# Attention's product with V: eight heads a visit on four column strips instead of four heads on two

## What was changed

`weigh_v` is called in slots 4, 6, 8 and 10 for eight heads, which fill all four strips of b_ct; first one head of every strip, then the other. pT has four buffers, two of them in the arena `late`. To make room there, xn takes the home of xe and ob that of res, and the waits that guard these homes are changed.

```diff
+HALVES = GS * KT
+PTS = 4
...
-        raw, xe, xn, h, z, hb = (late_view(GS, D) for _ in range(6))
+        raw, xe, h, z, hb = (late_view(GS, D) for _ in range(5))
+        xn = xe
...
-        pT = early_view(2, 4, SEQ)
+        pT_early, pT_late = early_view(2, 4, SEQ), late_view(2, 4, SEQ)
+        pT = [pT_early[:, 0], pT_early[:, 1], pT_late[:, 0], pT_late[:, 1]]
...
-        ob = late_view(GS, D)
+        ob = res
...
                         if later(f):
-                            act.wait_ge(out_ready, at(f - 1, 1, 1))
+                            act.wait_ge(out_sent, at(f - 1, 16, 16))
                         act.wait_ge(h1_ready, at(f, 1, 1))
                         act.activation(res[:], h1[:], ACT.Copy).then_inc(res_ready, 1)
...
                     if later(g):
-                        dve.wait_ge(normed1, at(g - 1, GS, GS))
+                        dve.wait_ge(scaled1, at(g - 1, 1, 1))
...
-                if q >= 2:
-                    dve.wait_ge(pv_done, at(a, STEPS, q - 1))
+                if q >= PTS:
+                    dve.wait_ge(pv_done, at(a, HALVES, (q - PTS) // 2 + 1))
                 elif later(a):
-                    dve.wait_ge(pv_done, at(a - 1, STEPS, STEPS + q - 1))
-                dve.tensor_copy(pT[:, q % 2].rearrange("p j n -> p (j n)"), b_pt[:]).then_inc(pT_ready, 1)
+                    dve.wait_ge(pv_done, at(a - 1, HALVES, (STEPS - PTS + q) // 2 + 1))
+                dve.tensor_copy(pT[q % PTS].rearrange("p j n -> p (j n)"), b_pt[:]).then_inc(pT_ready, 1)
...
-                        if later(c):
-                            dve.wait_ge(out_sent, at(c - 1, 16, 16))
                         dve.tensor_tensor(ob.rearrange("p s d -> p (s d)"), b_y[:], res.rearrange("p s d -> p (s d)"),
                                           ALU.add).then_inc(out_ready, 1)
...
-            def weigh_v(a, q):
-                s, c = divmod(q, QUADS)
-                t = c // 2
-                pe.wait_ge(pT_ready, at(a, STEPS, q + 1))
-                if q == 0:
+            def weigh_v(a, half):
+                s, t = divmod(half, KT)
+                pe.wait_ge(pT_ready, at(a, STEPS, 2 * half + 2))
+                if half == 0:
                     pe.wait_ge(vpad_ready, at(a, 2, 2))
 
                     if later(a):
                         pe.wait_ge(vs_ready, at(a - 1, 1, 1))
-                for j in (0, 2, 1, 3):
-                    hd = 4 * c + j
-                    r = hd % HT // 2 * 2 * DK
-                    m = pe.matmul(b_ct[r:r + 2 * DK, D * s + SEQ * t:D * s + SEQ * t + SEQ], vpad[:, s, hd, :],
-                                  pT[:, q % 2, j, :], start=(j % 2 == 0), stop=(j % 2 == 1))
+                for o in range(2):
+                    for strip in range(4):
+                        c, j = divmod(2 * strip + o, 4)
+                        r = 2 * DK * strip
+                        m = pe.matmul(b_ct[r:r + 2 * DK, D * s + SEQ * t:D * s + SEQ * t + SEQ],
+                                      vpad[:, s, HT * t + 2 * strip + o, :], pT[(2 * half + c) % PTS][:, j, :],
+                                      start=(o == 0), stop=(o == 1))
                 m.then_inc(pv_done, 1)
...
-                    if a is not None and 3 <= t < 3 + STEPS and t != 9:
-                        weigh_v(a, t - 3)
+                    if a is not None and t in (4, 6, 8, 10):
+                        weigh_v(a, (t - 4) // 2)
...
-                    if a is not None and t == 9:
-                        weigh_v(a, t - 3)
```

More of the change, by code:

```diff
@@ L511, in step @@
                     if a is not None and t == 10:
-                        act.wait_ge(pv_done, at(a, STEPS, STEPS))
+                        act.wait_ge(pv_done, at(a, HALVES, HALVES))
                         if later(a):
@@ L547, in step @@
                         if later(e):
-                            act.wait_ge(pv_done, at(e - 1, STEPS, STEPS))
+                            act.wait_ge(pv_done, at(e - 1, HALVES, HALVES))
                         for o in range(2):
```

## What the kernel has to compute

```python
attn = jax.nn.softmax(scores, axis=-1) + jnp.float32(1e-09)
ctx = jnp.einsum('bhqk,bkhd->bqhd', attn, v).reshape(B, S, D_MODEL)
return ctx @ Wo.T + bo
```

## The kernel as it stood

| | |
|---|---|
| time, median of 3 runs | 3471.71 us (3470.62 to 3474.3) |
| span of the profiled execution | 3467.7 us |
| PE busy, matmul | 3155.3 us (91%) |
| PE busy, weight load | 2726.1 us (79%) |
| DVE busy | 2576.5 us (74%) |
| ACT busy | 1796.8 us (52%) |
| POOL busy | 1447.6 us (42%) |

### One profiled run, no edit

The page is one execution under the profiler, slowest core; times in us unless marked ns, Lnnn a source line. Parts: engine busy times, 40 slices in busy tenths (PEclk is TensorE's granted clock), DMA queues, the critical chain, the costliest instruction groups (busy, mean ns, idle before and its releaser), DMA issues.

```text
span 3467.7 us, 79516 instructions
## 1 busy us (share of the span) xinstructions
PE 3155.3 (91%) x25344; PEld 2726.1 (79%) x25344; DVE 2576.5 (74%) x5948; ACT 1796.8 (52%) x6982; POOL 1447.6 (42%) x1939
## 2 busy tenths in 40 slices
PE   0008999999999999999999999999999999999998
PEld 0006888888888888888888888888888888888887
DVE  8976777777777777777777777777777777777764
ACT  1004555555555555555555555555555555555553
POOL 3012444444444444444444444444444444444433
PEclk9999999999999999999999999999999999999999
DMA  8631011101110111011101110111011101110110
GB/s 295 239 134 25 20 23 26 23 20 23 25 24 20 23 26 23 20 23 26 23 20 23 26 24 20 23 25 24 20 23 24 25 20 23 23 26 20 23 20 10
DMA packets 115652, 130.11 MB, mean 38 GB/s; under 512 B 13404, under 2 KB 103660, under 8 KB 115204
## 3 DMA queue, kind: packets, MB, share of 16 engines
q1 hardware_dynamic: 99488, 101.84, 12.8%
q0 software_dynamic: 6144, 16.79, 1.7%
q10 hardware_dynamic: 9572, 5.91, 0.6%
HBM read 74.15 MB, written 16.78 MB: 26 GB/s over the span
## 4 chain that ended last, share of the span: by engine, by line
PE 90%; DVE 5%; issue 3%; DMA 1%; POOL 0%; ACT 0%; SPq 0%; DVEq 0%; POOLq 0%
PE b_g L848 11%; PE b_g L850 9%; PE b_g L849 8%; PE b_ct L896 8%; PE b_pt L881 6%; PE b_s L850 5%; PE b_s L849 5%; PE b_s L848 5%; PE b_y L848 4%; PE b_y L849 4%; PE b_y L850 4%; PE b_s L867 4%; DVE lows L561 3%; PE b_m L1017 2%; PE b_m L848 2%
## 5 line engine op out<-in xcount | busy, mean ns | idle before, releaser
L449 ACT ACTIVATE early<-b_s,nm 128x128 f32<-128x128 f32 x2048 | 723.4, 366 | 405.1 <-DVE nm L643 394.5
L368 POOL TENSOR_TENSOR hh_lo<-late,hh_hi 128x256 fp32r<-128x256 f32 x640 | 471.6, 737 | 740.1 <-ACT hh_hi L462 734.3
L848 PE MATMUL b_g<-z2T_hi,gu_w_hi 128*128 128x256 f32 x2560 | 773.1, 302 | 0.0
L850 PE MATMUL b_g<-z2T_hi,gu_w_lo 128*128 128x256 f32 x2560 | 715.9, 280 | 0.0
L849 PE MATMUL b_g<-z2T_lo,gu_w_hi 128*128 128x256 f32 x2560 | 714.6, 279 | 0.0
L364 POOL TENSOR_TENSOR late<-late 128x256 f32<-128x256 f32 x512 | 391.7, 765 | 697.3 <-ACT late L529 369.0
L687 DVE SCALAR_TENSOR_TENSOR late<-late,b_g 128x256 f32<-128x256 f32 x640 | 268.4, 419 | 422.4 <-ACT late L537 410.1
L848 PEld LDWEIGHTS b_g<-z2T_hi,gu_w_hi 128*128 128x128 f32 x2560 | 483.0, 189 | 87.8 <-issue 62.6
L849 PEld LDWEIGHTS b_g<-z2T_lo,gu_w_hi 128*128 128x128 f32 x2560 | 484.0, 189 | 0.0
L850 PEld LDWEIGHTS b_g<-z2T_hi,gu_w_lo 128*128 128x128 f32 x2560 | 483.3, 189 | 0.0
L643 DVE TENSOR_REDUCE nm<-b_s 128x4 f32<-128x512 f32 x512 | 351.2, 686 | 91.9 <-PE b_s L850 91.7
(11 more groups left out here) (147 smaller groups left out, 7154.8 us busy)
## 6 DMA issues: line engine op xcount, KB each, us to landing
early<-in_table SPq DMA_DIRECT2D x58, 866.5 KB, 4.3
kbd<-early SPq DMA_DIRECT2D x512, 64.0 KB, 2.5
out<-late SPq DMA_DIRECT2D x64, 256.0 KB, 2.1
late<-in_table,gi POOLq DMA_INDIRECT x128, 2.9
late<-in_down ACTq DMA_DIRECT2D x1, 1024.0 KB
late<-in_gate ACTq DMA_DIRECT2D x2, 512.0 KB
late<-in_up ACTq DMA_DIRECT2D x2, 512.0 KB
late<-in_wq ACTq DMA_DIRECT2D x1, 256.0 KB
```

Source lines behind the costliest of these rows:

```text
L368: pool.tensor_tensor(hh[1][:, u % HBUF, :], hw[:, u % 2, :], hh[0][:, u % HBUF, :].bitcast(F32), ALU.subtract).then_inc(h_lo, 1)
L449: act.activation(pr[:, q % PRS, j, :], b_s[q % 2][:, SEQ * j:SEQ * j + SEQ], ACT.Exp, bias=nm[:, q, j:j + 1], accum_out=sm[:, s, hd:hd + 1 ...
L848: pe.matmul(dst, lhs[0], rhs[0], start=start, stop=False, **kw)
L850: return pe.matmul(dst, lhs[1], rhs[0], start=False, stop=stop, **kw)
```

## Measured

The edit saved 3.3% of the run time.

The kernel with the change takes 3356.6 us (median of 4 runs, 3354.79 to 3358.59); measured beside it, the kernel before takes 3473.01 us (4 runs). The ratio is 0.9669, with a 95% interval of 0.9655 to 0.9683: 116 us, or 3.3%, less.

A forecast was written before the change was run, and what follows sets the result against it. The prediction took TensorE to bound the kernel. From 3472 us it subtracted 156 us, made of 146 us for vanished visits and 10 us for switching, giving 3316 us, with a range of 3292 to 3435 us.

The forecast's parts named there:

- Four strips at once: Product with V on TensorE: four strips stream side by side, sixteen records need four beats, a visit stays about 0.57 us.
- The shared homes and the four buffers are off the path: Shared homes are reused after their last reader; with four buffers, copies of transposed P never wait for a same-slot visit.
- Each visit that vanishes saves 0.57 us and some switching: Product with V on TensorE: half of 512 visits vanish, 256 x 0.57 = 146 us, plus 10 us of switching cost.
- waits before a visit: Visits on TensorE: waits do not move ahead; each visit needs the copy of transposed P that the preceding transposition needs.
- VectorE has room for a shorter loop: VectorE, busy at 74%, has room for a loop that is 5% shorter.
- only two records stream at once: Chief rival, visits on TensorE: eight beats, 1.01 us a visit, 33 us saved in all, 3439 us; no separate chance given.
- they get in each other's way: Rival, visits on TensorE: records go one by one, 1.89 us a visit, 192 us more, 3664 us; slower had 0.06.

## Looking back

### Why the prediction was right, and what its sum had wrong

The prediction was that TensorE sets the time, that four column strips stream side by side as two had done, that a visit of eight heads (one call of `weigh_v`) therefore stays at 0.57 us, and that half of 512 visits vanish: 146 us, and 10 us of switching between kinds of work, for 3316 us. The kernel took 3356.6 us against 3473.0 us, 116 us less where 156 us were forecast.

*Four strips at once: right, and the main cause.* In the trace after, four records start every 0.11 us (a beat) where two did, and a visit of sixteen records takes 0.58 us, one of eight took 0.57 us. With the same four visits held on two strips, part of the heads overwriting the others, a visit took 1.00 us and the kernel 3453.0 us, against 3354.4 us on four strips in the same order and 3470 us for the kernel before: 99 of 116 us are gone, about 12 of them, by the traces, because TensorE ran at half clock behind more turns of the loop (11 of 13, against 3). With the four strips but still eight visits it took 3407.7 us, a gain of 62 us, with 9 such turns against 2 in the kernel before, about 11 us. So the strips are the main cause: four strips are worth 62 us with eight visits and 99 us with four, and fewer visits 17 us on two strips and 51 us on four. Together they save 37 us more than one by one (116 against 62 and 17 us). Filling and draining does not explain that, since by counts of beats and visits the two savings would simply add up. By the lengths of the slots (a slot is one of the 13 parts of a turn of the software pipeline), 0.33 us a group or 21 us of it lie outside the slots of the visits, mostly where the two kernels with one change alone ran more often at half clock; 0.21 us or 13 us are what a shorter visit in slot 9 does not save, because TensorE waits there for ScalarE.

*The shared homes and the four buffers are off the path: right.* Alone in the kernel before they gave 3472.2 us, a ratio of 1.0002 (0.9992 to 1.0012).

*Each visit that vanishes saves 0.57 us and some switching: the step that failed.* The prediction multiplied one duration by 256 and added 10 us for switching. Three of the four removed visits of a group stood behind a transposition and were worth 0.62 to 0.76 us by the lengths of slots 3, 5 and 7, 2.12 us together, or 136 us in 64 groups: more than the 0.61 us each that the sum gave them, 117 us. The price of switching was too small: 2.12 - 3 x 0.57 = 0.41 us a group, 26 us where 10 were given. Behind a transposition alone a visit's first weight load sat idle for 0.17 us, 64.1 us in 384 visits before and 32.2 us in 192 after. The fourth, in slot 9, was worth nothing. It lay between the transposition of the routing weights and their broadcast, which needs ScalarE's copy; before, 0.75 us with the visit, after, 0.74 us with nothing, 0.47 us of it a wait. The trace before shows this visit filling the gap; the prediction spoke of waits before a visit and did not ask what a visit hides behind it. With the third visit put back in slot 9 the kernel took 3308.8 us, 48 us less, and the wait, 29.8 us in all, was down to 0.5 us. The two errors have opposite signs and partly cancel, so that the forecast came as near as it did is in part luck.

*VectorE has room for a shorter loop: right in the main, but GpSimd and VectorE gave a little back.* In slot 6 TensorE now waits 0.18 us more for the low parts of an expert that GpSimd makes, 12 us in all. In slot 5 its weight loads wait 9.5 us in 18 times for VectorE's layer norm, before 3.8 us in 3, which is part of why that slot gave only 0.62 us. The sum by slots is then 136 - 12 = 124 us, and 0.17 us a group in small rises of the other slots (11 us, of which 6 us in slot 0, where half clock followed 6 turns of the loop and 2 before) make it 113 us, which is the difference of the two profiled spans. From the forecast: 156 us, less 39 us for the visit of slot 9, 19 us more for the other three, less 12 and 11 us, is 113 us.

*The rivals.* That only two records stream at once (3439 us) and that they get in each other's way (3664 us) are both refuted by the starts in the trace after. The price of the first was near: held on two strips, the kernel took 3453.0 us.

### What to carry to other kernels

A small product that fills a strip of columns is worth packing until all four strips hold work: here the beat stayed at 0.11 us, and filling and draining, 0.13 us before and 0.14 us after, were paid once for twice the work. Before a piece of work is taken out of a busy engine, look at what comes right behind it and for whom that waits: work that sits in a wait costs nothing and gives nothing when it goes (0.75 us with the visit in slot 9, 0.74 us without), and the place is better used for what cannot go. A removed piece is worth the distance between its neighbours with and without it, not its own length, and that is read slot by slot.

### What was not expected of the hardware

The order in which products for different strips are issued did not matter. A product leaves two records on its strip, which take two beats; with strips 0 and 1 issued in full before 2 and 3, the visit still took 0.59 us to the next work and started four records in its first 0.03 us or so. With only two strips holding work, in the same order, the third record started 0.13 us after the first, and the visit took 1.00 us. The records do not name their strip, but it follows that work for a free strip passes work that waits for a busy one. The Trainium skill, page "TensorEngine Tiling (Array Packing)", section "Key Properties", says that tiles operate independently; the trace agrees, with four starts per 0.11 us. The Trainium skill, page "TensorE: Matmul & The Clock Gate", section "The mechanism", says that matmuls start and end strictly in program order. With strips 0 and 1 issued in full first, and two beats for each product on its strip, strict order would put the first products of strips 2 and 3 no earlier than the second ones of strips 0 and 1: six beats or more, by an estimate from the rows 6 x 0.11 + 0.13 = 0.79 us. The measured 0.59 us, and four starts in the first beat, decide against it for these products.

At each of the 13 turns of the loop, four groups apart, TensorE waits about 2 us for nothing that the profile shows; behind some of them it then runs at half clock for about 3 us. The row of the waits in the kernel after, the first product behind one such turn, and the busy time of each engine in two stretches, behind this turn and a little later:

```profile
PE b_s L869 <- issue: 26.0, 13, 2.3
```

```profile
2061.88 0.60 PE L869 MATMUL b_s<-mask_b,ident_b 128*128 128x512 bf16 x1 [2.10 <-issue]
```

```profile
core 0: us, PE busy (x) PEld busy (x) DVE busy (x) ACT busy (x) POOL busy (x), PEclk, DMA share, GB/s
2061.80:2064.20 2.40, 2.31 (x7) 1.67 (x8) 0.39 (x1) 0.00 (x0) 0.25 (x1) 0.50 0.05 14
2066.70:2069.00 2.30, 2.30 (x15) 1.73 (x14) 2.02 (x4) 0.50 (x4) 1.27 (x2) 1.00 0.00 0
```

The granted clock is 0.50 in the first, the level of 1.2 GHz, and 1.00, 2.4 GHz, in the second; the product with the mask takes 0.60 us there and 0.39 us elsewhere. The half clock came after an idle time of 2.10 us. Slot 0, which begins there, then takes 4.6 to 4.9 us; its median is 3.24 us, so such a turn costs about 1.5 us. How many of the 13 turns are followed by half clock differs between the kernels: 2 before, 6 after, 3 with the strips in another order, 8 with the third visit in slot 9, 11 with four visits on two strips, 9 with eight visits on four. The idle times are 1.7 to 2.4 us at turns of both kinds, so why the clock falls at one turn and not at the next stays open. Between before and after the cost is small: slot 0 takes 3.27 us in the mean before and 3.37 us after, 6 us in all. Between kernels of the experiments it reaches 12 us.
